# Attention vectors as the stationary operand, the value bias as columns, the output elu read from PSUM, sixteen warm-up transposes: one change to an eight-core kernel of four chained graph layers

## The chip, the cores and the metric

The kernel runs on one Trainium2 chip, on all 8 of its cores. Each core works on 2 of 16 graphs and nothing passes between the cores. The metric is the device time in microseconds of the slowest core. Cores 0 to 3 are on one die and cores 4 to 7 on the other.

## The reference

For each graph there are 512 nodes of 256 features and one adjacency matrix of 512 x 512. Four layers follow each other, with residual sums and layer norms between them:

```python
# layer 0: GAT, 128 outputs; layer 2: GAT, 256 outputs; layer 3: GAT with 4 heads, then one output GAT
Wh = x @ W
e  = leaky_relu((Wh @ a_src)[:, None] + (Wh @ a_dst)[None, :])
out = softmax(where(adj, e, -inf)) @ Wh
# layer 1: attention with 8 heads of 32
q, k, v = x @ Wq.T + bq, x @ Wk.T + bk, x @ Wv.T + bv
out = concat_heads(softmax(where(adj, q k^T / sqrt(32), -inf)) @ v) @ Wo.T + bo
# layer 3 ends: elu on the 4 heads, output GAT, elu, then a feed-forward net and two layer norms
ffn = relu(out @ w1 + b1) @ w2 + b2
```

Two products with small vectors can be made once for all graphs. `Wh @ a` is `x @ (W @ a)`, so `W @ a_src` and `W @ a_dst` are kept as two more columns beside each `W`. The value bias goes through the attention unchanged, since softmax rows sum to one, so `bv @ Wo.T` is added to `bo` once.

## The kernel before, in words

All data is float32. A core keeps both graphs (b = 0 and 1) in flight. The work of a graph is cut into parts named by a letter: `a` is layer 0, `g` the projections and the 8 rounds of scores of layer 1 (4 heads and 128 nodes a round), `y` the values and the second half of queries and keys, `p` the transposes that TensorE does for some rounds, `h` the outputs of layer 1, `f` layer 2, `u`, `b` and `o` projection, attention and outputs of the 4 heads of layer 3, `c` its output GAT, `d` and `e` the feed-forward net and norms of each half of the nodes, and `w` what concerns weights alone. A part is a Python generator for each engine; a `yield` ends one step.

The order of the steps is written out by hand in the table `TURNS`, one text for each queue (SP, PE, ACT, POOL, DVE): "2a0 1w0" means two steps of part `a` of graph 0, then one step of part `w`. An engine executes its instructions in this order, whatever is ready behind. Semaphores do the rest. PSUM has 8 banks in three rings, `s` (4 banks), `x` (2) and `b` (2). `place_jobs` gives a bank to each job in the order in which PE comes to it, and PE waits in `free(job)` until the bank's last user has been drained.

Part `w` before the change has these steps. `first_weights` makes the two columns for layer 0 (L606). `attention_weights` makes the others with 128 x 128 blocks of the transposed weights as the stationary operand and the vectors as moving data of 2 columns: 4 products for layer 2 (L617), 16 for the heads (L623) and 16 for the output GAT (L633), cut into 8 PE steps. Each product is two instructions in the trace, since the data is float32. The results lie in two banks of the `b` ring and ACT copies them beside the weights (L966, L967, L971). `value_bias` transposes `bv`, loaded as the same row in all 128 partitions, with two transposes (L646), DVE copies them, PE multiplies with WO (L653), and DVE adds the sum to BO (L1467).

Ahead of all that PE does 36 transposes of the identity (`WARM_UP`, L593) and then waits for the first small weights (`s_early`, L594).

For the output GAT, `elu_output` on ACT takes a half of the nodes at a time: two scaled copies from PSUM to `outs` (L1065), `relu(-x)` of those (L1072), `exp` of that (L1075). DVE then makes `max(exp - 1, x)` (L1375).

Of the kernel before, what the change touches and what calls it, by code (L numbers as in the profile page):

```python
# [35 lines left out]
H3 = 4  # L36
# [69 lines left out]
def home(stream):  # L106
# [26 lines left out]
    "act":  # L133
# [7 lines left out]
    "pool":  # L141
        "1a0 1g0 1a1 1g1 4h0 1h1 1f0 2h1 1u0 1h1 1f1 1d0 1u1 1e0 1d0 1e0 1d0 1e0 1d1 1e1 1d1 1e1 1d1 1e1",
    "dve":
# [34 lines left out]
WARM_UP = 36  # L178
# [21 lines left out]
def fillings(stream, b):  # L200

    part = home(stream)
    for stage, h in STAGES[stream]:
# [7 lines left out]
        elif stage == "rest":  # L211

            yield [("products", 0, 0)]
            yield from (2 * K - 1) * [[]]
            yield [("products", 0, 1)]
            yield from (2 * K - 1) * [[]]
        elif stage == "bias":
            yield [("columns", 0, 0)]
            yield [("sum", 0, 0)]
        elif (part, stage) == ("c", "wh"):  # L220
            yield [(stage, h, t) for t in range(EARLY_TILES[b])]
# [56 lines left out]
def graph_layers(nc, x, adj, w, out):  # L278
    ctx = ExitStack()
    with ctx:  # L280
# [309 lines left out]
        def _(pe):  # L590
# [19 lines left out]
            def attention_weights():  # L610
# [20 lines left out]
                for k in range(H3 * K):  # L631
# [3 lines left out]
                    if k % 2 == 1:  # L635
                        if k == H3 * K - 1:
                            last.then_inc(job.full, 1)
# [922 lines left out]
```

## Time and profile before

| | |
|---|---|
| time, median of 3 runs | 354.33 us (353.46 to 354.68) |
| the profiled execution | 354.15 us |
| its span on the slowest core, core 0 | 352.0 us |
| spans of the 8 cores | 344.0 to 352.0 us |
| PE / DVE / ACT busy on core 0 | 312.3 / 211.5 / 204.9 us |

The time is 2.15 us longer than the span, since it holds what lies around the first and the last instruction. PE is TensorE's matrix products and PEld its loads of stationary operands, which run beside them. DVE is VectorE, ACT is ScalarE, POOL is GpSimd, SP issues the transfers. The granted clock is the share of full speed (2.4 GHz) that TensorE had.

### The profile page before, as it was taken

What the parts mean: (1) busy time and instruction counts of PE and PEld (TensorE: products, weight loads), DVE (VectorE), ACT (ScalarE), POOL (GpSimd) and SP (SyncE); (2) the same over time, 40 slices, a digit from 0 to 9 for tenths busy, and PEclk for the clock granted to TensorE, in tenths of its full rate; (3) what the DMA queues carried; (4) which work ended last, traced back from release to release, by engine and by line L of the source; (5) the groups of instructions that cost most, each with busy time, mean ns of one, the idle gap of its engine ahead of it and who ended that gap; (6) DMA issues with size and microseconds to landing.
All of it is one profiled execution on the core that took longest, in us unless ns stands there. A gap on an engine that the chain in (4) does not pass through costs nothing. (4 is left out here: it accounts for less than half of the span.)

```text
span 352.0 us, 5002 instructions; the slowest of 8 cores (344.0 to 352.0 us)
## 1 busy us (share of the span) xinstructions
PE 312.3 (89%) x1646; PEld 217.0 (62%) x1646; DVE 211.5 (60%) x551; ACT 204.9 (58%) x467; POOL 32.7 (9%) x35
## 2 busy tenths in 40 slices
PE   8679999998995879599999989999899999997870
PEld 8659667455453547266575657578576765786650
DVE  0136565477879998986938571705456383308485
ACT  2387254469773597477548892327799484227720
POOL 0102010000020000105010000100000210011222
PEclk9889995599999699899999999999999999999997
DMA  6899005225067367567421331001341422000002
GB/s 174 276 310 291 13 2 121 49 70 118 4 153 164 86 153 166 121 137 180 102 60 41 81 81 40 0 0 28 93 93 44 103 64 58 0 0 2 0 30 89
DMA packets 29720, 31.66 MB, mean 90 GB/s; under 512 B 3840, under 2 KB 27648, under 8 KB 29312
## 3 DMA queue, kind: packets, MB, share of 16 engines
q1 hardware_dynamic: 29696, 31.35, 35.7%
q8 instruction: 13, 0.21, 0.2%
q14 instruction: 11, 0.09, 0.1%
HBM read 9.32 MB, written 1.05 MB: 29 GB/s over the span
## 5 line engine op out<-in xcount | busy, mean ns | idle before, releaser
L810 PE MATMUL b_ring<-ptb,whb 128*128 128x512 f32 x128 | 56.8, 594 | 1.4 <-issue 0.9
L1022 ACT ACTIVATE Zg<-Zg,GQ 128x512 f32<-128x512 f32 x48 | 34.2, 716 | 21.6 <-DVE GQ L1282 21.5
L810 PEld LDWEIGHTS b_ring<-ptb,whb 128*128 128x128 f32 x128 | 23.9, 190 | 28.1 <-issue 27.7
L1293 DVE STREAM_TRANSPOSE Sg<-Zg 128x512 f32<-128x512 f32 x56 | 36.7, 689 | 3.1 <-DMA ptg<-Sg 1.6
L1282 DVE CUSTOM_DVE_ANT_1 Zg<-s_ring,mask 128x512 f32<-128x512 f32 x48 | 30.6, 681 | 8.7 <-PE s_ring L827 8.7
L730 PE MATMUL b_ring<-W,xtb 128*128 128x258 f32 x128 | 31.3, 386 | 0.3 <-ACT Zb L991 0.2
L740 PE MATMUL s_ring<-W,ht 128*128 128x258 f32 x128 | 29.1, 381 | 0.8 <-DVE ht L1331 0.8
L730 PEld LDWEIGHTS b_ring<-W,xtb 128*128 128x128 f32 x128 | 23.4, 191 | 7.6 <-issue 1.9
L740 PEld LDWEIGHTS s_ring<-W,ht 128*128 128x128 f32 x128 | 24.0, 190 | 5.4 <-DVE ht L1331 1.0
L1268 DVE CUSTOM_DVE_ANT_1 Zb<-Zb,mask 128x512 f32<-128x512 f32 x24 | 15.2, 689 | 19.0 <-ACT Zb L991 19.0
L1047 ACT ACTIVATE ex<-ht 128x1024 f32<-128x1024 f32 x8 | 8.5, 1063 | 22.5 <-DVE ht L1367 18.3
L1367 DVE TENSOR_TENSOR ht<-b_ring,rzbb 128x512 f32<-128x512 f32 x16 | 10.8, 677 | 15.6 <-PE b_ring L810 15.6
L976 ACT ACTIVATE whb<-b_ring 128x258 f32<-128x258 f32 x32 | 12.3, 391 | 13.5 <-PE b_ring L730 13.4
L1293 DVE STREAM_TRANSPOSE Sb<-Zb 128x512 f32<-128x512 f32 x24 | 16.1, 700 | 4.0 <-ACT Zb L1000 4.0
L1000 ACT ACTIVATE Zb<-Zb,Gb 128x512 f32<-128x512 f32 x24 | 17.6, 756 | 0.0
L1268 DVE CUSTOM_DVE_ANT_0 Zb<-Zb,mask 128x512 f32<-128x512 f32 x12 | 7.9, 684 | 16.0 <-ACT Zb L991 16.0
L991 ACT ACTIVATE Zb<-b_ring,whb 128x512 f32<-128x512 f32 x24 | 14.8, 704 | 3.4 <-issue 2.1
L659 PEld LDWEIGHTS b_ring<-ident,Zb 128*128 128x128 f32 x80 | 9.1, 147 | 9.7 <-issue 2.7
L659 PE MATMUL b_ring<-ident,Zb 128*128 128x128 f32 x80 | 12.1, 288 | 2.9 <-ACT ptb L976 1.3
L797 PE MATMUL s_ring<-whf,ptb 128*128 128x256 f32 x64 | 14.5, 381 | 0.0
L1022 ACT ACTIVATE Zb<-Zb,GQ 128x512 f32<-128x512 f32 x16 | 11.4, 716 | 5.2 <-DVE GQ L1282 5.1
L1331 DVE SCALAR_TENSOR_TENSOR ht<-ex,ht 128x1024 f32<-128x1024 f32 x8 | 9.7, 1215 | 5.9 <-ACT ex L1050 5.9
(221 smaller groups left out, 606.7 us busy)
## 6 DMA issues: line engine op xcount, KB each, us to landing
ptg<-Sg SPq DMA_DIRECT2D x96, 128.0 KB, 2.7
ptb<-Sb SPq DMA_DIRECT2D x48, 128.0 KB, 2.6
W<-w_dram SPq DMA_DIRECT2D x2, 1024.0 KB, 14.0
ptb<-Sg SPq DMA_DIRECT2D x16, 128.0 KB, 2.6
xb<-x_dram SPq DMA_DIRECT2D x2, 512.0 KB, 6.6
Zb<-adj_dram SPq DMA_DIRECT2D x1, 1024.0 KB, 8.3
ht<-w3t_dram SPq DMA_DIRECT2D x1, 1024.0 KB, 10.6
whb<-w4t_dram SPq DMA_DIRECT2D x1, 1024.0 KB, 13.7
```

Of the source, the lines that this page charges most:

```text
L659: return pe.transpose(job.bank[:, col:col + width], src, ident[:, :])
L730: last = pe.matmul(job.bank[:, t % per * n:(t % per + 1) * n], src[:, k, t * P:(t + 1) * P], wt, start=k == 0, stop=k == K - 1)
L740: last = pe.matmul(jobs["c", b, "wh", H3, t].bank[:, 0:D + 2], ht[:, k, t * P:(t + 1) * P], W4[:, k, :], start=k == 0, stop=k == H3 * K - 1)
L797: last = pe.matmul(job.bank[:, t % per * n:(t % per + 1) * n], turned_rows[:, j * N + t * P:j * N + (t + 1) * P], whs[:, j, 0:n], start=j ...
L810: last = pe.matmul(job.bank[:, :], whb[:, h % 2, j, k * P:(k + 1) * P], back_pt("b", b, h)[:, :, :, j, :].rearrange("p a t r -> p t a r"), ...
L976: act.activation(dst, src, ACT.Copy).then_inc(job.drained, 1)
L991: act.activation(z[:, t, :], job.bank[:, :], ACT.Prelu, bias=whs[:, t, n:n + 1], alpha=slope(part)).then_inc(done, 1)
L1000: act.activation(z[:, t, :], z[:, t, :], ACT.Exp, bias=G[part][:, which(part, b, h), t:t + 1], scale=-1.0, accum_out=ZS[part][:, which(par ...
L1022: act.activation(z, z, ACT.Exp, bias=GQ[:, q % 2, g:g + 1], scale=-1.0, accum_out=zs1[:, t, HG * m + g:HG * m + g + 1]).then_inc(probs["g" ...
L1268: dve.tensor_tensor_reduce(zt, zt, masked, -1.0, 3e38, ALU.add, ALU.min, G[part][:, which(part, b, h), t:t + 1]).then_inc(maxed[part].of(b ...
L1282: dve.tensor_tensor_reduce(z, scores, masked, -SCALE, 3e38, ALU.add, ALU.min, GQ[:, q % 2, g:g + 1]).then_inc(job.drained, 1)
L1293: dve.transpose(S[p][:, half, :, tile].rearrange("p c j r -> p c (j r)"), by_c(Z[p][:, t])).then_inc(turned(p, n, t)[0], 1)
```

## The change

It has five parts.

1. `attention_weights` turns the operands round. GpSimd spreads each vector over 32 columns (`spread_vectors`, three copies), and these 32 columns are the stationary operand; the weights are the moving data, 256 columns (128 for layer 2). Four such products write to the four groups of 32 partitions of one bank. There are 8 + 8 products in the first step and 4 in the second. ACT copies both results out, PE turns them with 4 + 1 transposes, and ACT puts every 32nd column beside the weights. These are 4 PE steps in place of 8.
2. `bv` is loaded as a column of 4-byte elements for each block of 128 (`BV`), and the broadcast column is the stationary operand for the product with WO. The two transposes and the copy are gone.
3. In `elu_output` ACT makes `relu(-x)` directly from PSUM, with the negated reciprocals as scale. DVE makes the scaled copies in its place, and one small operation for the negated reciprocals.
4. `WARM_UP` is 16 and no longer 36, and the wait for the first weights stands at `first_weights`, behind the first transposes of graph 0.
5. All texts in `TURNS` are new. In PE's, layer 0 of graph 0 comes up to its broadcast of columns (`fbc`) ahead of the first step of graph 1, and the five steps of `w` behind the first are spread over fewer places.

```diff
-        "2a0 1w0 1a0 1a1 1a0 1a1 1a0 2a1 3a0 1a1 2a0 2a1 1w0 3a1 2g0 1w0 2g0 1y0 1g0 3y0 3w0 1g0 1w0 1g1 1w0 1p0 1g1 "
-        "1g0 1w0 2g1 2p0 1g0 1p0 1y1 1g0 2p0 1h0 1g0 2p0 1y1 1p0 1g0 2p0 1h0 2y1 1w0 1g0 1h0 3p0 1g1 1p0 1h0 1p0 1h0 "
+        "2a0 1w0 3a0 2a1 1a0 1a1 1a0 1a1 1a0 1a1 2a0 2a1 1w0 3a1 2g0 3w0 2g0 1y0 1g0 2y0 1w0 1g0 1y0 1p0 1g1 1p0 1g1 "
+        "1g0 1y1 2g1 2p0 1g0 1y1 1p0 1g0 2p0 1y1 1h0 1g0 1h0 2p0 1g0 1p0 1h0 1p0 1g0 1p0 1h0 2p0 1g1 2p0 1y1 2h0 1g1 "
...
-WARM_UP = 36
+WARM_UP = 16
...
+                sp.dma_start(BV[:, :], w["bv"][0, :].rearrange("(k p) -> p k", k=K),
+                             allow_slow_non_contiguous=True).then_inc(s_w, 16)
...
                 pe.wait_ge(s_turned, 16 * N_TURNED)
+
+                pe.wait_ge(vectors_spread, 3)
                 job = jobs["w", 0, "products", 0, 0]
                 free(job)
-                for k in range(K):
-                    for o in range(K):
-                        pe.matmul(job.bank[:, 2 * k:2 * k + 2], w2t[:, o, k * P:(k + 1) * P], A2[:, o, :],
-                                  start=o == 0, stop=o == K - 1)
-                for k in range(K):
+                for o in range(K):
                     for h in range(H3):
-                        c = 2 * K + 8 * k + 2 * h
-                        for o in range(K):
-                            last = pe.matmul(job.bank[:, c:c + 2], w3t[:, h, o, k * P:(k + 1) * P], A3[:, o, h, :],
-                                             start=o == 0, stop=o == K - 1)
...
+                        pe.matmul(job.bank[DH * h:DH * (h + 1), 0:D], wide_a3[:, o, h, :],
+                                  w3t[:, h, o, :], start=o == 0, stop=o == K - 1)
+                for o in range(K):
+                    for g in range(H3):
+                        last = pe.matmul(job.bank[DH * g:DH * (g + 1), D:2 * D], wide_a4[:, o, :],
+                                         w4t[:, o, g * D:(g + 1) * D], start=o == 0, stop=o == K - 1)
+                last.then_inc(job.full, 1)
+                yield
...
-                        last = act.activation(outs[b][:, t, :], job.bank[:, n * D:(n + 1) * D], ACT.Copy,
-                                              scale=RZ["c"][:, b, t:t + 1])
-                    last.then_inc(job.drained, 1)
...
+                        last = act.activation(low[:, n * D:(n + 1) * D], job.bank[:, n * D:(n + 1) * D], ACT.Relu,
+                                              scale=minus_recips[:, b, t:t + 1])
+                    last.then_inc(elu_low["c"].of(b), 1)
...
+                        for n, t in enumerate(tiles):
+                            last = dve.tensor_scalar(outs[b][:, t, :], job.bank[:, n * D:(n + 1) * D], rz[:, t:t + 1], None,
+                                                     ALU.mult)
+                        last.then_inc(job.drained, 1)
```

## Rows read from the trace of the kernel before

**Rows 1.** The cores: span and mean granted clock of TensorE.
```profile
core 0: 352.0 us, clock 0.945
...
core 5: 344.0 us, clock 0.968
```
**Rows 2.** The page of core 0, part 1: busy time of PE.
```profile
PE 312.3 (89%) x1646; PEld 217.0 (62%) x1646; DVE 211.5 (60%) x551; ACT 204.9 (58%) x467; POOL 32.7 (9%) x35
```
**Rows 3.** Windows, core 0: length, busy PE, PEld, DVE, ACT, POOL, clock, DMA, GB/s.
```profile
12.00:16.00 4.00, 3.18 (x15) 3.19 (x16) 0.33 (x1) 0.90 (x2) 0.00 (x0) 0.58 0.86 257
...
52.00:72.00 20.00, 20.00 (x79) 12.83 (x78) 10.22 (x27) 8.74 (x26) 0.00 (x0) 0.57 0.35 80
72.00:110.00 38.00, 34.56 (x290) 20.39 (x289) 31.22 (x82) 30.44 (x76) 3.61 (x3) 1.00 0.43 98
...
170.00:320.00 150.00, 145.06 (x585) 99.56 (x583) 74.86 (x172) 88.22 (x189) 7.76 (x6) 1.00 0.22 50
```
**Rows 4.** Windows, core 5, the stretch that answers to 52 to 72 of core 0.
```profile
44.00:66.00 22.00, 21.91 (x131) 13.90 (x130) 16.71 (x45) 14.24 (x37) 1.02 (x1) 1.00 0.30 66
```
**Rows 5.** One line on two cores (core 0, core 5): ns, first and last start.
```profile
L1313 DVE RECIPROCAL rzs<-zs x4: 224/248/249, 79.8 to 161.4; 128x16 f32<-128x16 f32 x4
```
```profile
L1313 DVE RECIPROCAL rzs<-zs x4: 210/248/248, 72.0 to 153.6; 128x16 f32<-128x16 f32 x4
```
**Rows 6.** Groups of PE by line, core 0: busy us and mean ns of one.
```profile
L851 PE MATMUL x_ring<-ptg,v 128*32 128x256 f32 x128 | 7.7, 382 | 0.0
...
L797 PE MATMUL s_ring<-ptg 128*128 128x256 f32 x32 | 7.2, 379 | 0.0
```
**Rows 7.** Timeline of PE, core 5, 50 to 73 us: start, length, instructions.
```profile
50.68 1.84 PE L623 MATMUL b_ring<-A,ht 128*128 128x2 f32 x16
52.39 1.03 PE L633 MATMUL b_ring<-A,whb 128*128 128x2 f32 x8
53.35 1.14 PE L827 MATMUL s_ring<-xtb,qkt 32*128 32x512 f32 x8
...
57.68 1.14 PE L827 MATMUL s_ring<-qkt 32*128 32x512 f32 x8
...
68.33 1.14 PE L827 MATMUL s_ring<-qkt 32*128 32x512 f32 x8 [0.47 <-DVE GQ L1282]
...
72.28 1.14 PE L827 MATMUL s_ring<-xtb,qkt 32*128 32x512 f32 x8
```
**Rows 8.** Timeline, core 0, the head.
```profile
0.74 0.38 SPq L521 DMA_DIRECT2D xb<-x_dram  x1
...
1.53 6.21 PE L593 MATMUL x_ring<-ident 128*128 128x128 f32 x36 [1.53 <-POOL minus_half L1177]
...
11.10 1.23 DVE L1238 TENSOR_SCALAR mask<-Zb 128x2048 bf16<-128x2048 int32 x1 [11.10 <-DMA Zb<-adj_dram]
...
12.82 1.11 PE L659 MATMUL x_ring<-ident,xb 128*128 128x128 f32 x4 [2.06 <-DMA xb<-x_dram]
...
16.18 0.60 PE L659 MATMUL x_ring<-ident,wh 128*128 128x128 f32 x4
...
17.73 0.69 DVE L1268 CUSTOM_DVE_ANT_0 Zg<-Zg,mask 128x512 f32<-128x512 f32 x1 [5.40 <-ACT Zg L991]
...
25.76 3.98 PE L797 MATMUL s_ring<-wh,ptb 128*128 128x128 f32 x32
...
30.91 0.71 SPq L527 DMA_DIRECT2D BETA<-beta_dram  x1
```
**Rows 9.** Tile xb, core 0: its two loads, issue to landing.
```profile
DMA to landing us min/median/max: 3.9/6.6/9.3
```
**Rows 10.** DMA issues, core 0: the last weight load, us to landing.
```profile
BETA<-beta_dram SPq DMA_DIRECT2D x1, 128.0 KB, 6.2
```
**Rows 11.** Timeline, core 0, the elu of the output's second half.
```profile
331.02 0.84 ACT L1065 ACTIVATE xf<-s_ring,RZc 128x256 f32<-128x256 f32 x2 [0.97 <-PE s_ring L797]
...
333.56 0.69 DVE L1375 SCALAR_TENSOR_TENSOR xf<-xtg,xf 128x512 f32<-128x512 f32 x1 [2.64 <-ACT xtg L1075]
```

More of the change, by code:

```diff
@@ L211, in fillings @@
         elif stage == "rest":
[L213 to L216, printed above, removed]
+            for step in ("products", "columns"):
+                for n in range(2):
+                    yield [(step, 0, n)]
         elif stage == "bias":
-            yield [("columns", 0, 0)]
             yield [("sum", 0, 0)]
@@ L439, in before_in_ptb, with attention_columns @@
             return back[n - 2] if n >= 2 else None
-        def products(n):
-            job = jobs["w", 0, "products", 0, n]
+        def attention_columns(part):
+            job = jobs["w", 0, "columns", 0, 1 if part == "f" else 0]
             return job.drained, job.count
@@ new lines, in attention_weights @@
+                last.then_inc(job.full, 1)
+                yield
+                for n, (rows, source, blocks) in enumerate(((P, product_rows, 4), (K * DH, product_rows_2, 1))):
+                    job = jobs["w", 0, "columns", 0, n]
+                    drained(jobs["w", 0, "products", 0, n])
+                    free(job)
+                    for i in range(blocks):
+                        last = pe.transpose(job.bank[:, i * P:i * P + rows], source[0:rows, i * P:(i + 1) * P],
+                                            ident[0:rows, 0:rows])
+                    last.then_inc(job.full, 1)
+                    yield
@@ L640, in value_bias @@
             def value_bias():
                 pe.wait_ge(s_w, 16 * N_LOADS)
-                job = jobs["w", 0, "columns", 0, 0]
-                free(job)
-                for k in range(K):
-                    last = pe.transpose(job.bank[:, k * P:(k + 1) * P], bv_rows[:, k * P:(k + 1) * P], ident[:, :])
-                last.then_inc(job.full, 1)
-                yield
-                drained(job)
                 job = jobs["w", 0, "sum", 0, 0]
@@ L652, in value_bias @@
                 for k in range(K):
[L653 removed]
+                    last = pe.matmul(job.bank[:, 0:D], BV[:, k:k + 1].broadcast_to([P, P]), WO[:, k, :],
                                      start=k == 0, stop=k == K - 1)
@@ L720, in wh @@
                     elif h in (0, 9):
-                        pe.wait_ge(*products(0))
+                        pe.wait_ge(*attention_columns(part))
                 n = projected(part, b, h)[1] + 2
@@ L744, in output_nodes @@
                 if not later(b):
-                    pe.wait_ge(*products(1))
+                    pe.wait_ge(*attention_columns("c"))
                 early = K * (H3 - 1)
@@ L1063, in elu_output @@
                     act.wait_ge(job.full, job.count)
+                    low = exc[b][:, half * HALF * D:(half + 1) * HALF * D]
                     for n, t in enumerate(TILES[part]):
-                        last = act.activation(outs[b][:, t, :], job.bank[:, n * D:(n + 1) * D], ACT.Copy,
-                                              scale=RZ["c"][:, b, t:t + 1])
-                    last.then_inc(job.drained, 1)
-                    yield
-                    low = exc[b][:, half * HALF * D:(half + 1) * HALF * D]
-                    x = outs[b][:, TILES[part].start:TILES[part].stop, :].rearrange("p t d -> p (t d)")
-                    act.wait_ge(job.drained, job.count)
-                    act.activation(low, x, ACT.Relu, scale=-1.0).then_inc(elu_low["c"].of(b), 1)
+                        last = act.activation(low[:, n * D:(n + 1) * D], job.bank[:, n * D:(n + 1) * D], ACT.Relu,
+                                              scale=minus_recips[:, b, t:t + 1])
+                    last.then_inc(elu_low["c"].of(b), 1)
                     yield
@@ L1102, in steps @@
                         if part == "b" and not later(b) and h < 2:
-                            read = jobs["w", 0, "products", 0, 1]
+                            read = jobs["w", 0, "products", 0, 0]
                             act.wait_ge(read.full, read.count)
@@ L1371, in attn @@
                 else:
-                    for half, tiles in enumerate((TILES["d"], TILES["e"])):
+                    dve.wait_ge(*recips["c"].at(b, 1))
+                    if not later(b):
+                        read = jobs["h", 0, "oproj", 1, 1]
+                        dve.wait_ge(read.full, read.count)
+                        dve.wait_ge(*attended(B - 1))
+                    for half, tiles in enumerate((TILES["d"], TILES["e"])):
+                        job = jobs["c", b, "attn", H3, half]
+                        dve.wait_ge(job.full, job.count)
+                        dve.wait_ge(*elu_low["c"].at(b, 1 + half))
+                        for n, t in enumerate(tiles):
+                            last = dve.tensor_scalar(outs[b][:, t, :], job.bank[:, n * D:(n + 1) * D], rz[:, t:t + 1], None,
+                                                     ALU.mult)
+                        last.then_inc(job.drained, 1)
+                        yield
                         x = outs[b][:, tiles.start:tiles.stop, :].rearrange("p t d -> p (t d)")
+                        dve.wait_ge(job.drained, job.count)
                         dve.wait_ge(*ex_done["c"].at(b, 1 + half))
@@ L1461, in steps @@
                     elif stage == "bias":
-                        job = jobs["w", 0, "columns", 0, 0]
-                        yield from evacuate(job, bv_columns, job.bank[:, 0:D])
                         job = jobs["w", 0, "sum", 0, 0]
```

72 lines of the change are left out of this document (44 added, 28 removed), and 38 rows, old and new, of the table TURNS.

## The prediction

> **What bounds the kernel now.** I read the cores first, then the page, windows of stretches on two cores, PE's groups by line, the timeline of PE on core 5, and at last the head and the tail.
>
> The cores say most. They do the same work, yet core 0 needs 352.0 us and core 5 344.0, and core 5 has the higher clock [rows 1]. The time at half speed is 2 x (1 - clock) x span: 38.7 us on core 0, 22.0 on core 5. Between cores 0 and 5 that is 16.7 us more at half speed for 8.0 us more span, so nearly every microsecond that TensorE loses to the clock comes back at the end. The windows show where. From 52 to 72 us core 0 has a clock of 0.57 and PE without a gap; the same work on core 5, 44 to 66, runs at 1.00 [rows 3, 4]. The first reciprocal of layer 1 starts at 79.8 on core 0 and at 72.0 on core 5, the last at 161.4 and 153.6 [rows 5], and the spans end 8.0 apart. So 7.8 us are lost in one place, and the stretch behind, in which DVE is busy for 31.2 of 38 us [rows 3], gives none of it back.
>
> What came ahead of the fall on core 0 are the products of 2 columns. On core 5 the same order was run without a fall, so they don't make it fall every time; it lies on the edge.
>
> For the rest PE is busy 312.3 of 352.0 us [rows 2], and 145.1 of 150 from 170 to 320 [rows 3]. That stretch is work that the change hardly touches: it can only begin earlier. The sum is therefore made of shifts ahead of it, and of the tail.
>
> **The change part by part.** The sum is made against the profiled execution: a span of 352.0 us on core 0, 354.15 with what lies around it (2.15), which is 0.2 below the median of 354.33.
>
> *The clock between 52 and 72.* All 48 instructions of 2 columns that stand there go (16 of L623 and 32 of L633), and with them the only long run of such products. If the fall goes with them, every core runs this stretch as core 5 does: 7.8 us less on core 0. If it stays, 0. I take 7.8.
>
> *The thin products themselves, at full clock.* On core 5 the 16 of L623 hold PE from 50.68 to 52.39, and the next 8, of L633, to 53.35 [rows 7]. Three more groups of 8 follow, two of them between 53.35 and 57.68; at the same 0.96 each this makes 1.71 + 4 x 0.96 = 5.5 us. Two things take from it. The product of the bias with WO, four instructions of 256 columns, comes into this stretch: by the group of L797, 7.2 us for 32, it is 0.9 us. And rounds of scores follow each other on core 5 no faster than 72.28 - 68.33 = 3.95 us where no thin product stands between, with a wait for DVE's maxima in it [rows 7]; the round from 53.35 to 57.68 took 4.33, so of the 1.9 us that are taken out of it only 0.4 shorten the chain unless other PE work fills the rest. The bounds are 5.5 - 0.9 - 1.5 = 3.1 and 5.5. The new order can fill most of the gap with transposes and projections, and the bias product leaves a place further on, so I take 4.0.
>
> *The new products.* 32 instructions of 256 columns with 32 stationary columns, 8 of 128 columns, 5 transposes. The nearest row is L851, which has the same form (128*32, 128x256): 128 of them in 7.7 us, 0.06 each, though one takes 382 ns; four run beside each other [rows 6]. That gives 1.9 us, some 0.4 for the 8 short ones, and 0.1 for each transpose: 2.8 us. They replace 24 thin instructions ahead of the first queries, 8 of L617 and 16 of L623, at 0.12 each (0.96 for 8, above), 2.9 us. Then the transposes of the second result wait for an ACT copy of some 0.3 us. Sum: +0.3. If the four groups did not run beside each other they would cost 0.225 each, as L797 does [rows 6]: 32 x 0.165 = 5.3 us more; L851 makes that unlikely. So the bounds are 0 and +5.5.
>
> By the Trainium skill ("TensorEngine Tiling (Array Packing)", Key Properties) changing the tiling mode drains TensorE, a rule against this part. The trace has such changes: each group of L827 or L851 stands between full-width work, and the starts leave no visible gap [rows 7]. By the rule each of two groups would add a drain; by the rows nothing more is added.
>
> *GpSimd's three spreading copies* lie ahead of its first addition, where GpSimd has nothing to do. If one were late, PE would wait at the first products; those come some 10 us behind. 0 us.
>
> *The head.* The warm-up takes 6.21 us for 36 [rows 8], 0.17 each, so 16 end at 4.3 us. The first graph is issued at 0.74 and lands 3.9 us later [rows 8, 9], by 5 us. PE can start its transposes there instead of at 7.5. The next gain is in the order: PE today takes the broadcast of columns at 16.18, since a transposition of graph 1 stands ahead of it, and that graph takes 9.3 us to land: PE waits for it until 12.82 [rows 8, 9]. In the new order it doesn't stand there. Then the mask, ready at 12.33, is the next to be late, and the first maximum comes at about 12.5 instead of 17.73 [rows 8]: 5.2 us. ACT still has to copy graph 1's transposes ahead of the first exp, and that graph lands at about 12.8: I count 4.2 left. Against it stands the clock: today PE idles and works on narrow products from 7.7 us on, and from 12 to 16 the clock is 0.58 [rows 3]; with the shorter warm-up this begins at 4.3. I take 3.0 us of gain, with bounds of 4.5 and -1.0.
>
> *The bias ahead.* PE will wait for all weight loads at about 42 us, behind the first round of scores; today it does so tens of microseconds later. The last load is issued at 30.91 and lands 6.2 us later [rows 8, 10], at 37.1: 5 us of slack, less the 3 of the head. `BV` has 256 elements of 4 bytes in place of 128 rows of 1 KB. No row shows its price; it is one load among twelve on a queue that has drained by then. 0 us, with up to 2 us of wait as the bound.
>
> *The output elu.* Today 2.54 us lie between the start of L1065 and DVE's result operation, with the copies taking 0.84 of them [rows 11]. ACT now has two steps instead of three, and DVE's scaled copies run beside ACT's exp. That is 0.6 us on the chain of the second half. DVE gets some 0.8 us more work for each half, going by the 0.69 of L1268 for as many columns [rows 8] and one instruction more. For graph 0 PE covers that. For graph 1 DVE works through a queue of norms behind it, so the extra may eat the gain. I take 0.6; bounds 1.0 and -0.5.
>
> Sum: 352.0 - 7.8 - 4.0 + 0.3 - 3.0 - 0.6 = 336.9 us span; with 2.15 it is **339.0 us**.
>
> **The rivals.**
>
> *The clock still falls, on one core or more (0.22).* The time is that of the slowest core, so one core with a fall is enough. What speaks for it: core 5 shows that the fall is not bound to the thin products alone, and PE will have more pauses. Then the 7.8 us stay, but what is removed ran at half speed for about half of its instructions and cost core 0 some 2 us more than core 5. So 352.0 - 6.0 + 0.3 - 3.0 - 0.6 = 342.7, and 345 with what lies around it.
>
> *The short warm-up costs the head its speed (0.12).* PE stops at 4.3 us and TensorE falls to 1.2 GHz for the projections and for the 32 products of layer 0's attention. Those take 3.98 us today [rows 8]; at half speed they take up to 4 more, and the projections 1 more. The head then gains 3 - 5 = -2, and the time is 344. For it speaks the clock of 0.58 from 12 to 16 [rows 3], with all 36 transposes ahead of it. Against it: PE waits for ACT and for transfers there most of the time. The Trainium skill states ("TensorE: Matmul & The Clock Gate", Part 1) that "the default state is throttled, and activity releases the throttle"; by that rule the twenty transposes taken away were worth something, and this rival is what it would do.
>
> *The rounds absorb the gain (0.06).* From 72 to 110 us DVE is busy 82% [rows 3]. If the new order makes DVE the limit from 40 us on, the shifts ahead of it end in waits. 350 to 353 us. The pair of cores speaks against it: 7.8 us went through that stretch whole [rows 5].
>
> *The clock stays low over the rounds (0.05), slower.* With less to do, PE is idle more often while DVE and ACT do maxima and exp, and TensorE could be at half speed for the whole of 40 to 110 us. On core 0, 16.7 us at half speed cost 8.0, 0.48 for each. From a span of 336.9 the old one is reached with 31 us more at half speed; 70 us would give 370 us span. Against it: from 72 to 110 PE is busy 34.6 of 38 with a clock of 1.00 [rows 3].
>
> *Better than forecast (0.07).* The head gives all of 4.5, the thin products 5.5, and the new orders close some of the 3.4 us that PE stands idle from 72 to 110 [rows 3]: 332 to 334.
>
> **How the numbers follow.** My forecast has the remaining 0.48, with 335 to 343 as its own range (the bounds of the middle, head and tail taken together). The range that is to hold the time goes up through the second and third case and leaves out the absorbing and slow cases and the best one: 334.5 to 348. 0.3% is 1.1 us, about what a measurement of this kernel tells from no change. Faster by more: 0.48 + 0.22 + 0.12 + 0.07 and a third of the absorbing case, 0.91. Within 0.3%: 0.03. Slower: 0.06.
>
> **What would show it.** In the profile after: no row of 2 columns but L606's; a group of 32 products of form 128*32, 128x256 of about 1.9 us; the clock at 1.00 from 40 to 70 us on all eight cores; the spans of the cores within 3 us of each other; the first maximum at 12.5; the first reciprocal of layer 1 near 79.8 - 14.5 = 65; the stretch of 150 us with PE full beginning near 155. The prediction is wrong if cores still differ by 8 us, if the new products take over 4 us, or if the first reciprocal is early and the end is not.

## The result, and the profile after

The changed kernel takes 338.75 us, the median of 4 runs (338.13 to 340.55). The kernel before took 354.5 in the same comparison, 4 runs (353.46 to 355.1). The ratio is 0.9567, with a 95% interval of 0.9522 to 0.9612. In some executions below part of the cores ran at a granted clock of 0.81 for 150 us or more; these executions are left out of every time, and the profiles of experiments 1 and 2, where this began at 100 us or later, are read only ahead of 100 us.

The profiled execution took 340.55 us, the longest of the four, with a span of 338.0 on core 6. The fastest and the slowest cores stand in the list of cores, which answers to [rows 1]:

```profile
core 4: 331.4 us, clock 0.971
core 5: 336.1 us, clock 0.961
core 6: 338.0 us, clock 0.957
```

The page's first part for core 6 answers to [rows 2]. PE is busy for 15.0 us less. Since the span fell by 14.0, it is still the engine that is full.

```profile
PE 297.3 (88%) x1597; PEld 206.3 (61%) x1597; DVE 214.4 (63%) x560; ACT 204.0 (60%) x465; POOL 34.2 (10%) x38
```

**Where the time went.** Five landmarks cut each core's span: the first product of queries and keys (L881 before, L885 after), the first and the last reciprocal of layer 1 (L1313, now L1334), and the first and the last relu of the heads (L1047, now L1056). In us:

| stretch | before, core 0 | after, core 6 | difference | mean of 8 cores, before / after |
|---|---|---|---|---|
| start to first q/k product | 38.7 | 38.1 | -0.6 | 37.8 / 34.5 |
| to first reciprocal | 41.1 | 30.8 | -10.3 | 38.3 / 30.7 |
| to last reciprocal | 81.6 | 84.0 | +2.4 | 81.9 / 83.5 |
| to first relu of heads | 19.2 | 17.4 | -1.8 | 19.2 / 17.5 |
| to last relu of heads | 121.0 | 116.0 | -5.0 | 121.1 / 116.0 |
| to the end | 50.4 | 51.7 | +1.3 | 50.3 / 52.1 |

These are the windows of core 6 between the same landmarks; columns as in [rows 3].

```profile
38.00:69.00 31.00, 29.23 (x139) 17.06 (x139) 22.00 (x61) 20.35 (x51) 1.01 (x1) 1.00 0.29 64
...
68.90:152.90 84.00, 68.11 (x499) 41.26 (x500) 71.99 (x192) 57.38 (x145) 6.21 (x6) 0.92 0.55 123
152.90:170.30 17.40, 16.66 (x92) 10.56 (x91) 13.17 (x37) 9.38 (x25) 6.27 (x4) 1.00 0.46 102
170.30:286.30 116.00, 115.23 (x470) 78.95 (x470) 64.21 (x147) 77.24 (x166) 2.28 (x2) 1.00 0.28 62
286.30:338.00 51.70, 37.33 (x181) 30.88 (x179) 29.15 (x85) 18.79 (x39) 13.58 (x12) 0.95 0.06 21
```

The clock is 1.00 from 38 to 69 us. On all eight cores it stays there from 24 to 92; the fall of [rows 3] is gone everywhere.

From the first to the last reciprocal core 0 before has this window:

```profile
79.80:161.40 81.60, 68.81 (x495) 41.97 (x488) 72.07 (x192) 57.82 (x146) 6.24 (x6) 0.94 0.56 126
```

DVE does the same work, 192 instructions and 72 us; what grew are its pauses, from 9.5 to 12.0 us. Its waits name most of them; these are the rows that changed most, and the largest (us in total, times, longest). Before, core 0:

```profile
DVE Zg L1282 <- PE s_ring L827: 3.7, 3, 1.8
DVE Sg L1293 <- DMA ptg<-Sg: 1.6, 3, 1.0
...
DVE whf L1245 <- PE b_ring L730: 0.7, 1, 0.7
```

After, core 6:

```profile
DVE Zg L1299 <- PE s_ring L831: 3.5, 3, 1.7
DVE Sg L1310 <- DMA ptg<-Sg: 3.2, 3, 1.6
DVE whf L1262 <- PE b_ring L734: 2.2, 2, 1.5
DVE xf L1368 <- PE b_ring L801: 1.3, 1, 1.3
```

PE has 15.9 us without work there, and a fall of the clock in it:

```profile
100.00:112.00 12.00, 9.96 (x35) 5.75 (x36) 10.53 (x29) 4.72 (x12) 1.02 (x1) 0.57 0.53 119
```

The timeline of PE on core 6 shows the new pieces, and the pause in which that fall begins.

```profile
29.46 1.07 PE L625 MATMUL b_ring<-ht,rzbg 128*32 128x256 f32 x16
30.35 1.05 PE L629 MATMUL b_ring<-whb,rzbg 128*32 128x256 f32 x16
...
36.80 0.63 PE L637 MATMUL b_ring<-whf,rzbg 128*32 128x128 f32 x8
37.36 0.66 PE L646 MATMUL b_ring<-ident,rzx 128*128 128x128 f32 x4
37.94 0.27 PE L646 MATMUL b_ring<-ident,rzbg 64*128 64x64 f32 x1
38.15 1.98 PE L885 MATMUL s_ring<-xtg,WQ 128*128 128x512 f32 x4
...
48.25 1.03 PE L657 MATMUL b_ring<-WO,BV 128*128 128x256 f32 x4
...
101.08 2.09 PE L831 MATMUL s_ring<-ht 32*128 32x512 f32 x8 [3.58 <-DVE GQ L1299]
```

The 32 wide products take from 29.46 to 31.4. L657, the product of the value bias, has no wait ahead of it. L831, a round of scores, waits 3.58 us for maxima, which DVE makes.

The window from the first to the last relu of the heads on core 0 before is one that the prediction did not cut out. PE had 3.7 us of pauses in it where after it has 0.8. The 470 instructions of both windows are not all the same ones, as the rows below show.

```profile
180.60:301.60 121.00, 117.31 (x470) 79.32 (x470) 63.02 (x140) 77.97 (x167) 5.04 (x3) 1.00 0.23 53
```

PE's waits from the last reciprocal to the last relu name these pauses (us in total, times, longest). Before, core 0:

```profile
PE b_ring L659 <- DVE RZb L1306: 1.1, 1, 1.1
PE b_ring L810 <- issue: 0.9, 1, 0.9
PE s_ring L740 <- DVE ht L1331: 0.8, 1, 0.8
...
```

After, core 6:

```profile
PE s_ring L663 <- POOL rzx L1236: 0.5, 1, 0.5
PE x_ring L663 <- ACT ptb L985: 0.4, 1, 0.4
...
```

The view has seven such rows before, 4.5 us together, and four after, 1.4 us. They are short, each for another releaser.

One piece of work changed sides of the last landmark. The second product of graph 0's feed-forward net is 16 instructions. On core 0 before, 8 of them stood ahead of the last relu at 301.6:

```profile
292.07 1.89 PE L953 MATMUL x_ring<-FF,qkt 128*128 128x256 f32 x8
```

On core 6 after, all 16 stand behind the last relu at 286.3, the first 8 of them here:

```profile
302.95 1.97 PE L957 MATMUL x_ring<-FF,qkt 128*128 128x256 f32 x8 [0.34 <-ACT Zb L1000]
```

So some 1.8 us of the 5.0 that the heads' stretch lost are in the last stretch now. In that one PE was busy for 36.2 of 50.4 us and is for 37.3 of 51.7: its pauses, 14.3 and 14.4 us, did not change.

**The head** differs from core to core. On core 6 PE's timeline has the weights late and TensorE slow:

```profile
8.50 1.01 PE L612 MATMUL b_ring<-A,whf 128*128 128x2 f32 x4 [2.42 <-DMA W<-w_dram]
9.98 3.81 PE L734 MATMUL s_ring<-W,xtf 128*128 128x130 f32 x16 [0.47 <-ACT W L985]
...
15.90 0.69 DVE L1285 CUSTOM_DVE_ANT_0 Zg<-Zg,mask 128x512 f32<-128x512 f32 x1 [3.27 <-ACT Zg L1000]
```

On core 4 the same projection takes 2.03 us, since the clock holds to 12 us, and the first maximum starts 4.9 us sooner:

```profile
7.02 2.03 PE L734 MATMUL s_ring<-W,xtf 128*128 128x130 f32 x16 [0.54 <-ACT W L985]
...
9.52 0.43 PE L663 MATMUL x_ring<-ident,wh 128*128 128x128 f32 x2 [0.26 <-ACT wh L985]
...
11.01 0.69 DVE L1285 CUSTOM_DVE_ANT_0 Zg<-Zg,mask 128x512 f32<-128x512 f32 x1
```

### The profile page after: what moved, and what is told of

Same layout as the page of the kernel before. It is cut to its first block and busy times, and to the rows that moved or that the text cites. A ratio compares the mean times of both kernels' runs of the same rounds, so it can differ in the third digit from the quotient of the medians.

```text
span 338.0 us, 4924 instructions; the slowest of 8 cores (331.4 to 338.0 us)
## 1 busy us (share of the span) xinstructions
PE 297.3 (88%) x1597; PEld 206.3 (61%) x1597; DVE 214.4 (63%) x560; ACT 204.0 (60%) x465; POOL 34.2 (10%) x38
## 3 DMA queue, kind: packets, MB, share of 16 engines
HBM read 9.19 MB, written 1.05 MB: 30 GB/s over the span
## 5 line engine op out<-in xcount | busy, mean ns | idle before, releaser
L1031 ACT ACTIVATE Zg<-Zg,GQ 128x512 f32<-128x512 f32 x48 | 34.3, 717 | 15.6 <-DVE GQ L1299 15.6
L1310 DVE STREAM_TRANSPOSE Sg<-Zg 128x512 f32<-128x512 f32 x56 | 36.3, 689 | 5.3 <-DMA ptg<-Sg 3.2
L734 PE MATMUL b_ring<-W,xtb 128*128 128x258 f32 x128 | 31.4, 386 | 2.2 <-ACT whb L985 1.2
L1285 DVE CUSTOM_DVE_ANT_1 Zb<-Zb,mask 128x512 f32<-128x512 f32 x24 | 15.6, 687 | 14.8 <-ACT Zb L1000 14.7
L1310 DVE STREAM_TRANSPOSE Sb<-Zb 128x512 f32<-128x512 f32 x24 | 15.9, 694 | 6.9 <-ACT Zb L1009 6.8
L1056 ACT ACTIVATE ex<-ht 128x1024 f32<-128x1024 f32 x8 | 8.4, 1053 | 19.6 <-DVE ht L1388 18.7
L1285 DVE CUSTOM_DVE_ANT_0 Zb<-Zb,mask 128x512 f32<-128x512 f32 x12 | 10.9, 947 | 14.3 <-ACT Zb L1000 14.3
L831 PE MATMUL s_ring<-ht 32*128 32x512 f32 x64 | 10.6, 737 | 6.3 <-DVE GQ L1299 6.3
L801 PE MATMUL s_ring<-whf,ptb 128*128 128x256 f32 x64 | 14.6, 380 | 0.3 <-ACT ptb L985 0.3
## 6 DMA issues: line engine op xcount, KB each, us to landing
W<-w_dram SPq DMA_DIRECT2D x2, 1024.0 KB, 12.6
ht<-w3t_dram SPq DMA_DIRECT2D x1, 1024.0 KB, 10.3
```

The costliest lines, as they stand in the source:

```text
L734: last = pe.matmul(job.bank[:, t % per * n:(t % per + 1) * n], src[:, k, t * P:(t + 1) * P], wt, start=k == 0, stop=k == K - 1)
L801: last = pe.matmul(job.bank[:, t % per * n:(t % per + 1) * n], turned_rows[:, j * N + t * P:j * N + (t + 1) * P], whs[:, j, 0:n], start=j ...
L1031: act.activation(z, z, ACT.Exp, bias=GQ[:, q % 2, g:g + 1], scale=-1.0, accum_out=zs1[:, t, HG * m + g:HG * m + g + 1]).then_inc(probs["g" ...
L1285: dve.tensor_tensor_reduce(zt, zt, masked, -1.0, 3e38, ALU.add, ALU.min, G[part][:, which(part, b, h), t:t + 1]).then_inc(maxed[part].of(b ...
L1310: dve.transpose(S[p][:, half, :, tile].rearrange("p c j r -> p c (j r)"), by_c(Z[p][:, t])).then_inc(turned(p, n, t)[0], 1)
```

## The experiments

The experiments ran in three groups, each on a chip of its own. The first four had four runs of the kernel before beside them, at 354.08 to 355.81 (median 354.36). The next four had none that can be compared. The last four had six, at 353.52 to 354.62. The changed kernel ran in none of the three groups, so a difference to its 338.75 is one across groups.

**1. Most thin products out of the kernel before.** In both loops the products of 2 columns are made for a part of the indices only. That leaves out 20 of the 36 products, 40 instructions (the expectation says 32 of 36); one product of 32 columns is added ahead of each loop.

```diff
-                        for o in range(K):
+                        for o in range(K if k == 0 or h == H3 - 1 else 0):
                             last = pe.matmul(job.bank[:, c:c + 2], w3t[:, h, o, k * P:(k + 1) * P], A3[:, o, h, :],
...
-                    for o in range(K):
+                    for o in range(K if k == H3 * K - 1 else 0):
                         last = pe.matmul(job.bank[:, 2 * k:2 * k + 2], w4t[:, o, k * P:(k + 1) * P], A4[:, o, :],
```

> The kernel before, with 40 of the 48 late thin instructions left out (32 of the 36 products of 2 columns for the heads' second block and the output GAT are not made, so those columns hold other values); orders, warm-up, bias and elu as before. Theory A (the thin run tips the clock): no core has a fall between 50 and 72 us, the first reciprocal of layer 1 comes at 70 to 71 us on every core, and the time is about 354.5 - 7.8 - 2.4 = 344. Theory B (the thin run has no part in the fall, it comes from the order of work around it): most cores still fall there and only the PE time goes, 350 to 352.

One execution stands, at 350.86 us. The clock still falls behind 50 us, on all eight cores. By 2 x (1 - clock) x length over 44 to 76 us, each core is at half speed for 6.8 to 10.2 us; in the kernel before it was 17.0 on two cores, 13.7 on three, 6.9 on two and none on core 5. PE's timeline on core 3:

```profile
52.27 1.43 PE L829 MATMUL s_ring<-xtb,qkt 32*128 32x512 f32 x8 [1.61 <-ACT xtb L1136]
...
57.45 2.09 PE L829 MATMUL s_ring<-qkt 32*128 32x512 f32 x8
```

A round takes 2.09 us at the fallen clock and 1.14 at the full one [rows 7]. With most of the thin products gone PE stands still for 1.61 us at the same place. The time is what theory B expected. So leaving them out is not enough in the old order, and "the fall goes with them" is no complete account: what takes their place matters. Whether the pause or the few thin products that stay tip the clock is not told apart here; experiment 3 has the pause without them.

**2. The same products, widened.** The instructions stay, but all 64 of both loops (the expectation says 48) have 128 moving columns instead of 2. The first loop is changed in the same way as the second:

```diff
-                        last = pe.matmul(job.bank[:, 2 * k:2 * k + 2], w4t[:, o, k * P:(k + 1) * P], A4[:, o, :],
+                        last = pe.matmul(job.bank[:, 2 * k:2 * k + P], w4t[:, o, k * P:(k + 1) * P],
+                                         A4[:, o, :].unsqueeze(1).broadcast_to([P, P // 2, 2]),
                                         start=o == 0, stop=o == K - 1)
```

> The kernel before with the same number of instructions in the same places, but 128 moving columns in 48 of the 72 thin ones (the two vectors repeated 64 times; the right two columns stay). An instruction of 128 columns takes about as long as a thin one, 0.12 us, since both wait for their 128 x 128 load. Theory A1 (it is the few columns that let the clock fall, not the number of instructions): no fall between 50 and 72 us with the same PE time, about 354.5 - 7.8 = 346.5. Theory A2 (it is the frequent loads, or the place): falls as before, 354 to 356.

One execution, 347.68 us. No core has a fall from 48 to 100 us, and first q/k product to first reciprocal is 33.3, as on core 5 of the kernel before (33.1) and 5.0 below the mean of before. The window of core 2, and one group of 8 from PE's timeline on core 3, as long as the thin group of 8 on core 5 [rows 7]:

```profile
44.00:66.00 22.00, 21.50 (x127) 14.07 (x130) 17.68 (x50) 15.91 (x41) 1.02 (x1) 1.00 0.37 85
```

```profile
51.14 1.05 PE L634 MATMUL b_ring<-A,whb 128*128 128x128 f32 x8
```

Same order, same number of instructions, no work saved: only the fall is gone. This shows that the few columns of these products tip the clock, and not their number or their place.

**3. Part 1 alone, in the old orders.** `attention_weights`, the spread vectors and the jobs are those of the change, in the places that the table gave them before.

```diff
             yield [("products", 0, 0)]
-            yield from (2 * K - 1) * [[]]
             yield [("products", 0, 1)]
-            yield from (2 * K - 1) * [[]]
+            yield from 4 * [[]]
+            yield [("columns", 0, 0)]
+            yield [("columns", 0, 1)]
```

> The kernel before with the first part of the change alone (vectors as stationary operand, GpSimd's spreading copies at its start, the turned result in two steps); orders, warm-up of 36, bias and output elu as before. My theory: no fall between 50 and 72 us on any core, first reciprocal of layer 1 at 70 to 72 us, and 344 to 346 in all, so that more than half of the 15.8 us come from this part. Rival: the new orders were needed for it, since the steps stand where the old ones stood; then 349 to 353.

One execution, 357.46 us: no gain. The fall is on every core, 13.6 to 17.1 us at half speed from 44 to 76. On core 3 (window, then PE's waits):

```profile
52.00:72.00 20.00, 13.93 (x46) 7.12 (x47) 9.42 (x26) 8.87 (x25) 0.00 (x0) 0.66 0.35 79
```

```profile
PE b_ring L649 <- ACT W L987: 4.6, 1, 4.6
...
PE s_ring L841 <- ACT xtb L1153: 2.2, 1, 2.2
```

PE is busy 13.93 of 20 us; on core 0 before it was full in the same window [rows 3]. L649 turns the results. The second of the two turns waits 4.6 us for L987, with which ACT takes the columns of the first turn out of their bank, and which in the old order of ACT comes late; PE's next work is queued behind it. The clock falls behind the 2.2 us wait of L841 on every core, with no thin product near. The product that costs less is worth nothing while the orders don't fit it.

**4. All of the change but part 1.** The thin products return in the new orders, at the first two steps of `w` behind the first.

```diff
-                for o in range(K):
-                    for h in range(H3):
-                        pe.matmul(job.bank[DH * h:DH * (h + 1), 0:D], wide_a3[:, o, h, :],
-                                  w3t[:, h, o, :], start=o == 0, stop=o == K - 1)
...
+                        c = 8 * k + 2 * h
+                        for o in range(K):
+                            pe.matmul(job.bank[:, c:c + 2], w3t[:, h, o, k * P:(k + 1) * P], A3[:, o, h, :],
```

> The changed kernel with its first part undone: products of 2 columns as before, 64 instructions in one run at about 28 us and 8 behind it, in the new orders; all other parts of the change stay. Theory A: this run costs 72 x 0.12 = 8.6 us in place of about 3.3, so 5 us, and tips the clock behind it for 10 to 17 us, another 5 to 8: about 349 in all. Rival (the fall depended on the old place at 50 us, among rounds of scores): only the 5 us come back, 344.

349.19, 350.48 and 351.71 us; ratio to the kernel before 0.9877, with a 95% interval of 0.9809 to 0.9945. PE's timeline on core 2, and a window of it:

```profile
24.85 4.49 PE L626 MATMUL b_ring<-A,ht 128*128 128x2 f32 x32
29.20 6.97 PE L631 MATMUL b_ring<-A,whb 128*128 128x2 f32 x32
...
37.76 5.31 PE L796 MATMUL s_ring<-ob,ptb 128*128 128x128 f32 x32
```

```profile
28.00:40.00 12.00, 12.00 (x58) 12.00 (x58) 1.38 (x4) 1.45 (x4) 0.53 (x1) 0.50 0.38 115
```

The second group of 32 takes 0.22 us each where the first took 0.14. On core 2 the clock falls near 27.5 us, inside the run; on all eight cores it is at 0.50 for 8 us or more within 28 to 44, with PE never idle from 28 to 40. The 32 products of graph 1's layer 0, 5.31 us here, take 3.74 at full clock in the changed kernel:

```profile
29.30 3.74 PE L801 MATMUL s_ring<-ob,ptb 128*128 128x128 f32 x32
```

The first q/k product comes at 45.8 in the mean, against 34.5; from there on every stretch is within 1 us of the changed kernel's. So nearly all of the 11.7 us (350.48 to 338.75) lie in one place. Part 1 gives nothing in the old orders (357.46, from one execution) and 11.7 in the new ones; the orders and the rest give 3.9 without part 1 and some 19 with it.

**5. The warm-up as before.**

```diff
-WARM_UP = 16
+WARM_UP = 36
```

> The changed kernel with 36 warm-up transposes in place of 16. My theory of the head: the first transposes of graph 0 begin at 7.1 to 7.5 us in place of 5.0, but the first weights land at about 8 us in either case and hold the next step, so little is lost there; the clock falls later (at 12, not at 8) and the projections run at full speed. First product of queries 0 to 1 us later or up to 1 us earlier than in the changed kernel (32.5 to 38.1 us over the cores), 338 to 340 in all. Rival (the short warm-up is what costs or brings the head): 2 us or more either way.

338.19, 338.40, 338.75, 339.50 us. The q/k product comes 1.1 us later in the mean and within a narrower spread (34.5 to 36.8, against 32.5 to 38.1), and the slowest core sets the time. No difference in time shows either way.

**6. The head in the old order.** PE's table, and ACT's in the same manner:

```diff
-        "2a0 1w0 3a0 2a1 1a0 1a1 1a0 1a1 1a0 1a1 2a0 2a1 1w0 3a1 2g0 3w0 2g0 1y0 ...
+        "2a0 1w0 1a0 1a1 1a0 1a1 1a0 2a1 3a0 1a1 2a0 2a1 1w0 3a1 2g0 3w0 2g0 1y0 ...
```

> The changed kernel with the order of layer 0's steps as before on PE and ACT (graph 1's transposes ahead of graph 0's broadcast of columns); warm-up of 16 and all else as changed. My theory: the new order of the head brought most of its 3.3 us (mean over the cores, at the first product of queries), so that product comes at 36 to 39 us and the time is 341 to 342. Rival (mask and transfers set the head, not the order): no change, 338.8.

342.25, 342.28, 343.63 us: 3.5 above the changed kernel, and 3.7 above experiment 5 of the same group, which differs in the warm-up too. The q/k product is 4.3 later in the mean than in the changed kernel. PE on core 1: the transposes of graph 1 (13.09) again stand ahead of graph 0's columns (16.58), which core 4 above had before 10.

```profile
13.09 1.11 PE L663 MATMUL x_ring<-ident,xb 128*128 128x128 f32 x4 [0.30 <-DMA xb<-x_dram]
...
16.58 0.78 PE L663 MATMUL x_ring<-ident,wh 128*128 128x128 f32 x4
```

**7. The old elu.** ACT makes the scaled copies and then relu from them; DVE's copies are gone.

```diff
-                        last = act.activation(low[:, n * D:(n + 1) * D], job.bank[:, n * D:(n + 1) * D], ACT.Relu,
-                                              scale=minus_recips[:, b, t:t + 1])
+                        last = act.activation(outs[b][:, t, :], job.bank[:, n * D:(n + 1) * D], ACT.Copy,
+                                              scale=RZ["c"][:, b, t:t + 1])
```

> The changed kernel with the output elu made as before (ACT's scaled copies, then relu of those; no scaled copies on DVE), orders as changed. Expected from the timeline of the last half: 0.6 us later, 339.4. Rival: the extra DVE work ate the gain, then 338.5 or less. A third possibility is that ACT's longer steps of graph 0 stall its queue near 275 us, 1 us more.

339.53, 340.06, 340.90 us, 1.5 above experiment 5 and 1.3 above 338.75, though the ranges overlap (338.13 to 340.55). The stretch to which it belongs, behind the last relu of the heads, is 52.8 us in the mean, against 52.1: 0.7 for this part.

**8. One addition of GpSimd earlier.** In the changed kernel GpSimd's addition of BETA (L1224, 2.80 us) runs beside a maximum of DVE, and the slowest of four such maxima takes 2830 ns. One step of GpSimd's order is moved.

```diff
-        "1w0 1a1 1a0 1g0 1g1 4h0 1h1 1f0 2h1 1u0 1h1 1f1 1d0 1e0 1u1 1d0 1e0 1d1 1e0 1d0 1e1 1d1 1e1 1d1 1e1",
+        "1w0 1a1 1a0 1g0 1g1 4h0 1h1 1f0 2h1 1u0 1h1 1f1 1d0 1u1 1e0 1d0 1e0 1d1 1e0 1d0 1e1 1d1 1e1 1d1 1e1",
```

> The changed kernel with one pair exchanged in GpSimd's order: the addition of BETA for graph 1 (128 x 1024, 2.8 us) ahead of graph 0's second addition of B2, as before the change. In the changed kernel it runs at 301.2 to 304.0 us beside a maximum of the last attention on DVE, which takes 2.83 us there in place of 0.69, with exp, transposes and the last attention behind it. If the two hinder each other, the maximum takes 0.7 us again and the end comes 1.5 to 2.1 us earlier, about 337. Rival: the chain there has slack, 338.8.

The four maxima, after and then with the step moved (ns min, median, max; first and last start):

```profile
L1285 DVE CUSTOM_DVE_ANT_0 Zb<-Zb,mask x4: 680/700/2830, 301.1 to 306.2; 128x512 f32<-128x512 f32 x4
```

```profile
L1285 DVE CUSTOM_DVE_ANT_0 Zb<-Zb,mask x4: 680/686/718, 300.8 to 305.9; 128x512 f32<-128x512 f32 x4
```

The maximum is as short as its neighbours again, 0.68 us, but DVE then waits for PE:

```profile
304.68 0.69 DVE L1515 TENSOR_TENSOR ob<-x_ring,ob 128x512 f32<-128x512 f32 x1 [2.58 <-PE x_ring L957]
```

That wait was 0.43 us with the slow maximum. The last stretch takes 51.9 us in the mean, against 52.1, and the time is 337.69 and 339.64 us. The 2.1 us were slack: DVE's next instruction stands waiting for L957, the product of the feed-forward net that is now behind the last relu.

**9 to 12. Transposes as filling.** `fill` issues transposes of the identity into a bank that nobody reads. In 9, 16 of them stand behind graph 0's last transposes of layer 0. In 10, 8 more stand behind its broadcast of columns and 10 behind graph 1's first transposes. In 11, 24 stand in the pause of PE near 100 us, and none in the head. 12 has all of these and the moved addition of 8.

```diff
+                    if (part, b, k) == ("a", 0, K - 1):
+                        fill(rings["s"][3][0], 16)
...
+                        if (part, stage, b, t) == ("h", "oproj", 0, T - 1):
+                            job = jobs["f", 0, "xpose", 2, 0]
+                            free(job)
+                            fill(job.bank, 24)
```

> The changed kernel with 16 more transposes of the identity on PE, into a PSUM bank not yet used, right behind the first transposes of graph 0, where PE idles from 6.1 to 8.5 us for the first weights. Theory: what spreads the cores at the first product of queries (32.5 to 38.1 us) is whether the clock falls by 8 us or by 12, and the late cores set the time. With the pause filled no core falls before 12, all are at 33 to 35.5 there, and the time is 336 to 337. Rival: the spread comes from the transfers (landing of the second graph, weights), then nothing changes, 338.8, or the filling delays the first weights' product, 339.5.

> As the one before, with 8 more transposes behind graph 0's broadcast of columns and 10 behind graph 1's first transposes, so that the pauses up to 18 us are filled too. Theory: no fall before 20 us on most cores, first product of queries at 32.5 to 34.5, 335.5 to 336.5. Rival: PE waits for ACT there anyway, the filling only keeps the clock up and its own length delays the steps behind, 337 to 339.

> The changed kernel with 24 transposes of the identity behind graph 0's output projection, where PE idles 3.6 us (97.5 to 101.1 on core 6) and the clock then is at half for 8 to 12 us. They write to the bank that the next transposes will overwrite. Theory: the fall at 96 to 112 us goes, the stretch from the first to the last reciprocal of layer 1 takes 81 us in place of 82.5 to 84.8, and the time is 336.5 to 337. Rival: DVE sets the pace there (busy 10.5 of 12 us), so a PE at full speed only waits, 338.8.

> The three fillings together (16, 8, 10 and 24 transposes) and the early addition of BETA. If the effects are separate, 338.8 - 2.5 (head) - 2 (middle) = 334 to 335; if only one of them holds, 336.5.

| kernel | us, median (range) | ratio to before | first q/k product, 8 cores | first to last reciprocal, mean |
|---|---|---|---|---|
| changed | 338.75 (338.13 to 340.55) | 0.9567 | 32.5 to 38.1 | 83.5 |
| 9, first | 338.34 (337.87 to 338.81) | 0.9555 | 34.8 to 36.3 | 82.7 |
| 10, head | 340.21 (338.58 to 340.50) | 0.9595 | 34.0 to 34.8 | 83.8 |
| 11, middle | 339.66 (337.34 to 340.35) | 0.9580 | 32.3 to 37.5 | 82.8 |
| 12, all | 337.35 (336.59 to 339.18) | 0.9536 | 34.2 to 35.1 | 82.5 |

With 10 no core has a fall ahead of 20 us, and the cores come to the first q/k product within 0.8 us of each other, but the time is not shorter. The mean of the cores there is 34.3 against 34.5: the fast cores lose what the slow ones gain. And the slowest core of its profile, core 1, comes there at 34.0, 4.1 us ahead of core 6 of the changed kernel, and then needs 85.4 us for the rounds where that one needed 84.0, with 17.1 us of them at half speed. With 11 the fall at 96 to 104 us is gone on four cores (a later one, behind 108, stays). The same window of core 1, after and then with 11:

```profile
92.00:112.00 20.00, 13.66 (x57) 7.93 (x55) 17.88 (x51) 10.11 (x27) 1.02 (x1) 0.74 0.63 141
```

```profile
92.00:112.00 20.00, 14.51 (x89) 10.07 (x87) 19.28 (x55) 10.28 (x26) 1.02 (x1) 1.00 0.66 146
```

With TensorE at full speed DVE is busy for 19.28 of the 20 us, so there is no more to gain there. From 92 to 152 us a core is at half speed for 6.8 us in the mean with 11, and for 12.0 in the changed kernel; from the first to the last reciprocal it takes 0.7 us less. The four cores without the early fall take 81.9 us in the mean, the other four 83.6. Kernel 12 has the lowest median of all, but its interval (0.9505 to 0.9566) overlaps that of the changed kernel; 1.4 us of gain is likely and not shown.

## Why the prediction came out as it did

The time, 338.75 against 339.0, is nearer than the steps are, and that is luck: against the forecast the four stretches are off by +2.1, +1.5, +2.4 and -4.9 us, which cancel to +1.1. In span, slowest core of the profiled executions against slowest core, 15.1 us less were forecast and 14.0 measured, and four stretches make it up:

*The head: -3.0 forecast, and +0.3 for the new products that lie in it; -0.6 measured; the mean of the cores is -3.3.* The step is right in the mean, and experiment 6 shows its mechanism. It failed in taking one core for all. "The first maximum comes at about 12.5" holds for the mean (12.6 over 8 cores, 11.0 on core 4), but it comes at 15.9 on core 6, where the weights land later and TensorE runs at half speed earlier. Since the metric is the slowest core, the spread of 5.6 us at the q/k product (3.2 before) took most of the gain. The rival "the short warm-up costs the head its speed" did not come: with 36 transposes the q/k product is 1.1 us later in the mean. The new products themselves were sized nearly right: 32 in 1.9 us, 8 in 0.6, and 0.9 for five transposes, where 1.9, 0.4 and 0.5 were counted. (The terms of that step, 2.8 - 2.9 + 0.3, give 0.2 and not 0.3.)

*The clock and the thin products: -7.8 and -4.0 forecast, -10.3 measured.* The fall is gone on all cores, and experiments 2 and 4 show that the thin products bring it. Core 5, which had none, took 33.1 us for this stretch before, so 8.0 of the 10.3 are the fall's. But "if the fall goes with them" was right for a reason that it did not contain: experiments 1 and 3 take the thin run out in the old orders and keep a fall, as PE then waits at the same place. The other 2.3 us, 33.1 to 30.8, are what is left for the term of the thin products, which was mis-sized at 4.0 with a lower bound of 3.1. PE's busy time in the stretch fell by 3.5 us, from 32.5 (core 5 before) to 29.0: 48 thin instructions went, and the bias product (1.0 us) and 8 more instructions of the values' projection (2.0) came in. Its pauses grew by 1.2, from 0.6 to 1.8. The new order has a share in this figure, and no run takes the two apart.

*The rounds: 0 forecast, +2.4 measured (mean +1.6).* DVE, the fullest engine there, has 2.5 us more of pauses. Its waits for a transfer (1.6 to 3.2), for projections (0.7 to 2.2) and for L801 (none to 1.3) grew by 4.4 us, and the others shrank. So the new order costs something here, a small part of the case "the rounds absorb the gain". The clock has a share in it. In the changed kernel the rounds took 81.7 us on the core that was at half speed for 6.9 of them, 82.5 and 83.1 on the two with 10.3, and 83.8 to 84.8 on the five with 13.7. Core 6 is one of these, and core 0 before had 10.2. In the kernel before the length did not go with it: 81.6 to 82.7 at 10.2, 81.3 to 82.1 at 13.6. Experiment 11 takes nearly half of the time at half speed away and gets 0.7 us back. So of the case "the clock stays low over the rounds" this much came: not more time at half speed in the mean (12.0 us, and 11.5 before), but one that costs more than it did. Why it costs more in the new order is open.

*Behind the last reciprocal: -0.6 forecast, -5.5 measured (mean -5.0).* This step failed: "that stretch is work that the change hardly touches: it can only begin earlier." [Rows 3] had 4.9 us of pauses in 150, and the new orders closed most of them: 3.1 us by the waits above. Two experiments tie this to the new orders: behind the last reciprocal the mean of the cores is 190.6 us before and 190.8 with part 1 in the old orders, but 186.2 with the new orders and without part 1, and 185.6 in the changed kernel. The elu gave its 0.6: experiment 7 has 0.7 in its stretch and 1.3 to 1.5 in the time. Of part 5 I had costed only the head. The other 2.4 us of the 5.5 are busy time that PE's rows count less for the same work; why is open. Which of the moved steps closed which pause was not tried one by one, and stays open too. The last stretch is 1.3 us longer with its pauses as before: 8 instructions of the feed-forward net, some 1.8 us, came into it.

Of the marks that the prediction set, these were met: no thin row but the first weights' (L612), the 32 products of 1.9 us, the clock of 1.00 from 40 to 70, the full stretch from near 155 (152.9), and the first reciprocal near 65 (65.2 in the mean, though 68.9 on core 6). The first maximum was met in the mean and missed on core 6, and the spans lie within 6.6 us of each other, not within 3. Of these 6.6, between core 6 and core 4, 5.6 are there at the first q/k product. That isn't all that spreads cores: in kernel 12 they come there within 0.9 us, and their spans lie 4.6 apart.

## What to carry to other kernels

A run of matmuls with few moving columns can cost more by the clock that falls with it than by its own length: look at the granted clock and at the mean of the instructions that follow. Turning the operands round pays only with an order of the queues in which the copy between the two steps is early; try the edit and the order apart and together, since here nothing and 3.9 us apart made 15.8 together. Before calling a stretch full, add up its pauses: of 4.9 in 150 us a new order closed some 3. Where the slowest core is the metric, read a term on all cores before taking its size from one. And when two stretches change in opposite ways, look whether work went over the landmark between them.

## What the runs showed of the hardware

TensorE fell to half speed with no pause of PE's at all: 12.00 of 12 us busy at a clock of 0.50, in a window that begins inside a run of 64 instructions of 2 columns (experiment 4). In the old order 7 of 8 cores fell with these instructions at 2 columns and none with 128, in about the same time each (8 in 1.03 and 1.05 us; experiment 2). The Trainium skill says of the clock ("TensorE: Matmul & The Clock Gate", Part 1) that "the default state is throttled, and activity releases the throttle"; the trace agrees where a pause stands ahead of a fall (L831), and shows besides that an occupied PE can fall too.

A maximum over 512 columns on DVE took 2.83 us beside a GpSimd addition of 2.80 us, and the same one 0.68 with the addition moved.

Four stationary operands of 32 columns, side by side, took 0.06 to 0.07 us for each instruction of 256 columns, also where the mode changes: 1.07 us for the 16 at 29.46. The Trainium skill ("TensorEngine Tiling (Array Packing)", Key Properties) says that such a change drains TensorE; against the 16 x 0.06 us of [rows 6] this leaves about 0.1 us at the most for the drain here.
